# Two of six patch chunks go whole into the embedding product, and every engine's order changes

## The diff under test

Chunks 0 to 3 are split as before. Chunks 4 and 5 are neither rounded nor subtracted: for each tile one fp32 product of the loaded chunk takes the place of the three fp32r products, and waits only for the load. The normalised rows now lie over chunks 0 to 2, the softmax rows over chunks 2 and 3, and their transposes reach into chunk 4, so the first copy of transposed softmax rows waits until all tiles of the embedding have been kept. The lists of TensorE, ScalarE, VectorE and GpSimd have a new order; that of the transfer queue is the same. Only their beginnings are shown.

```diff
 PE_ORDER = _order("""
-patchA2 patchA3 patchA4 patchA5 patchB2 patchB3 patchB4 patchC2 patchC3 patchC4 norm0 patchB5 patchE0 qk0
-norm1 patchC5 v0 patchD2 patchD3 patchD4 qk1 patchD5 patchE1 rope0 norm2 patchE2 patchE3 v1 qk2 score0
-norm3 patchE4 rope1 shift0 patchE5 qk3 probT0 score1 v2 norm4 shift1 mix0 score2 rope2 probT1 shift2 qk4
...
+patchA2 patchA3 patchA4 patchA5 patchB2 patchC2 patchC3 patchB3 patchC4 patchC5 norm0 patchB4 patchB5 qk0
+norm1 patchE0 v0 patchD2 norm2 qk1 patchE1 patchD3 patchE2 rope0 patchD4 patchD5 qk2 v1 score0 patchE3
+patchE4 norm3 rope1 shift0 patchE5 qk3 score1 probT0 v2 shift1 norm4 mix0 score2 rope2 qk4 shift2 probT1
...
 ACT_ORDER = _order("""
-centre0 norm0 centre1 keep0 qk0 norm1 keep1 keep2 centre2 rms0 v0 qk1 norm2 rms1 v1 centre3 keep3 qk2
-norm3 exp0 rms2 keep4 centre4 qk3 probT0 exp1 v2 norm4 probT1 exp2 rms3 qk4 attnT0 exp3 probT2 v3 attnT1
...
+centre0 norm0 keep0 centre1 centre2 qk0 keep1 norm1 rms0 v0 keep2 qk1 norm2 centre3 rms1 qk2 keep3 v1
+norm3 exp0 rms2 centre4 keep4 qk3 probT0 exp1 v2 norm4 rms3 exp2 probT1 qk4 v3 attnT0 probT2 exp3 rms4
...
 DVE_ORDER = _order("""
-embed0 centre0 embed1 embed2 parts0 squares0 add0 rootms0 rms0 embed3 rope0 parts1 squares1 rootms1 rms1
-top0 parts2 rope1 squares2 embed4 top1 parts3 rootms2 rms2 top2 rope2 squares3 mix0 rootms3 add3 top3
...
+embed0 centre0 embed1 embed2 parts0 squares0 add0 rootms0 rms0 parts1 rope0 embed3 squares1 rootms1 rms1
+top0 parts2 rope1 squares2 embed4 top1 squares3 rootms2 rms2 parts3 rope2 top2 mix0 rootms3 add3 rms3
...
 POOL_ORDER = _order("""
-headeps0 root0 headeps1 root1 swap0 beta0 swap1 cut0 add1 load0 headeps2 root2 swap2 cut1 cut2 add2
-headeps3 load1 headeps4 swap3 bias0 cut3 root3 cut4 root4 load2 swap4 add4 cut5 reroot0 bias1 cut6 bias2
...
+bias0 root0 root1 headeps0 swap0 load0 beta0 headeps1 swap1 add1 cut0 headeps2 load1 root2 swap2 headeps3
+cut1 add2 cut2 load2 root3 swap3 cut3 root4 headeps4 cut4 swap4 add4 cut5 reroot0 bias1 cut6 reroot1
...
+SPLIT = 4
...
         minus_ident = sb("minus_ident", [P, P], f32r)
         x_room = xw_in[:].rearrange("p k n -> p (k n)")
-        prob = x_room[:, T:T + 2 * HEADS * VROW].rearrange("p (u n) -> p u n", u=2)
-        room = T + 2 * HEADS * VROW
+        room = T + NT * DIM
+        ln = x_room[:, T:room].rearrange("p (t n) -> p t n", t=NT)
+        prob = x_room[:, room:room + 2 * HEADS * VROW].rearrange("p (u n) -> p u n", u=2)
+        room += 2 * HEADS * VROW
         probT = x_room[:, room:room + 2 * GROUPS * ROWS].rearrange("p (u g n) -> p u g n", u=2, g=GROUPS)
+        room += 2 * GROUPS * ROWS
         rsum = sb("rsum", [P, 2, HEADS])
         attnT = sb("attnT", [P, KD, T])
-        room += 2 * GROUPS * ROWS
-        ln = x_room[:, room:room + NT * DIM].rearrange("p (t n) -> p t n", t=NT)
-        room += NT * DIM
         attn = x_room[:, room:room + 2 * DIM].rearrange("p (u h d) -> p u h d", u=2, d=HD)
...
 
 
-            pool.wait_ge(patch_lo, KP)
+            pool.wait_ge(patch_lo, SPLIT)
             probs = prob.rearrange("p u (h k) -> p (u h) k", k=VROW)
...
             nc.scalar.copy(rows_hi[:], rows_in[:]).then_inc(sel_hi_made, 1)
             nc.scalar.copy(sel[:], sel_in[:]).then_inc(sel_hi_made, 1)
-            for k in range(KP):
+            for k in range(SPLIT):
                 act.wait_ge(patch_in[k], 16)
...
                 act.wait_ge(stat_step, 2 * t + 2)
                 if t == 0:
-                    act.wait_ge(patch_lo, KP)
+                    act.wait_ge(patch_lo, SPLIT)
                 nc.scalar.activation(ln[0:n, t, :], ps[0:n, t, 0:DIM], ACT.Identity, bias=mv[0:n, 0, t, 0:1],
...
 
             def keep_probT(p):
+                if p == 0:
+                    act.wait_ge(h0_kept, NT)
                 if p >= 2:
...
             nc.vector.tensor_tensor(out=rows_lo[:], in0=rows_in[:], in1=rows_hi[:].bitcast(f32),
                                     op=ALU.subtract).then_inc(rows_lo_made, 1)
-            for k in range(KP):
+            for k in range(SPLIT):
                 dve.wait_ge(patch_hi, k + 1)
...
                 a, n = TILES[t]
                 pe.wait_ge(patch_lo, k + 1)
-                m = split_product(ps[0:n, t, 0:DIM], [(x_hi[:, k, a:a + n], w_lo[:, k, :]),
-                                                      (x_lo[:, k, a:a + n], w_hi[:, k, :])], False, k == KP - 1)
-                if k == KP - 1:
-                    m.then_inc(embedded[t], 1)
+                split_product(ps[0:n, t, 0:DIM], [(x_hi[:, k, a:a + n], w_lo[:, k, :]),
+                                                  (x_lo[:, k, a:a + n], w_hi[:, k, :])], False, False)
 
...
                               True, False)
 
+            def embed_whole(t, k):
+
+                a, n = TILES[t]
+                pe.wait_ge(patch_in[k], 16)
+                m = split_product(ps[0:n, t, 0:DIM], [(xw_in[:, k, a:a + n], xw_in[:, k, T:T + DIM])], False, k == KP - 1)
+                if k == KP - 1:
+                    m.then_inc(embedded[t], 1)
+
             def embed(t, k):
                 if t == NT - 1 and k == 0:
                     embed_rows(t)
-                embed_upper(t, k)
-                embed_lower(t, k)
+                if k < SPLIT:
+                    embed_upper(t, k)
+                    embed_lower(t, k)
+                else:
+                    embed_whole(t, k)
 
```

More of the change, by code:

```diff
@@ L90 @@
 PE_ORDER = _order("""
-patchA2 patchA3 patchA4 patchA5 patchB2 patchB3 patchB4 patchC2 patchC3 patchC4 norm0 patchB5 patchE0 qk0
-norm1 patchC5 v0 patchD2 patchD3 patchD4 qk1 patchD5 patchE1 rope0 norm2 patchE2 patchE3 v1 qk2 score0
-norm3 patchE4 rope1 shift0 patchE5 qk3 probT0 score1 v2 norm4 shift1 mix0 score2 rope2 probT1 shift2 qk4
-attnT0 score3 mix1 probT2 shift3 v3 attnT1 score4 mix2 rope3 probT3 proj0 shift4 attnT2 mix3 v4 score5
-probT4 rope4 attnT3 shift5 mix4 probT5 score6 mix5 attnT4 renorm0 shift6 proj1 attnT5 score7 probT6 proj2
@@ L96 @@
-shift7 mix6 probT7 renorm1 attnT6 mix7 renorm2 proj3 attnT7 ffn0 proj4 ffn1 ffn2 renorm3 ffn3 ffn4
-renorm4 ffn5 ffn6 ffn7 ffn8 down0 down1 ffn9 step0 ffn10 ffn11 step1 step2 step3 step4 step5""")
-ACT_ORDER = _order("""
-centre0 norm0 centre1 keep0 qk0 norm1 keep1 keep2 centre2 rms0 v0 qk1 norm2 rms1 v1 centre3 keep3 qk2
-norm3 exp0 rms2 keep4 centre4 qk3 probT0 exp1 v2 norm4 probT1 exp2 rms3 qk4 attnT0 exp3 probT2 v3 attnT1
-rms4 probT3 exp4 attnT2 v4 rescale0 probT4 exp5 probT5 attnT3 attnT4 exp6 renorm0 attnT5 probT6 exp7
@@ L102 @@
-rescale1 probT7 renorm1 rescale2 attnT6 renorm2 attnT7 gate0 hid0 rescale3 gate1 gate2 renorm3 hid1
-rescale4 gate3 hid2 renorm4 gate4 hid3 gate5 hid4 gate6 hid5 gate7 hid6 hid7 gate8 hid8 gate9 hid9 gate10
-gate11 hid10 hid11""")
-DVE_ORDER = _order("""
-embed0 centre0 embed1 embed2 parts0 squares0 add0 rootms0 rms0 embed3 rope0 parts1 squares1 rootms1 rms1
-top0 parts2 rope1 squares2 embed4 top1 parts3 rootms2 rms2 top2 rope2 squares3 mix0 rootms3 add3 top3
-mix1 parts4 rms3 squares4 top4 rope3 mix2 proj0 rootms4 mix3 rms4 top5 rope4 mix4 top6 mix5 cut7 proj1
@@ L109 @@
-top7 renorm0 proj2 mix6 renorm1 mix7 renorm2 proj3 up0 proj4 hid0 up1 renorm3 up2 hid1 up3 hid2 renorm4
-up4 hid3 up5 hid4 up6 hid5 hid6 up7 down0 up8 down1 hid7 up9 hid8 up10 hid9 hid10 up11 hid11 down2 down3
-down4""")
+patchA2 patchA3 patchA4 patchA5 patchB2 patchC2 patchC3 patchB3 patchC4 patchC5 norm0 patchB4 patchB5 qk0
+norm1 patchE0 v0 patchD2 norm2 qk1 patchE1 patchD3 patchE2 rope0 patchD4 patchD5 qk2 v1 score0 patchE3
+patchE4 norm3 rope1 shift0 patchE5 qk3 score1 probT0 v2 shift1 norm4 mix0 score2 rope2 qk4 shift2 probT1
@@ new lines @@
+v3 score3 mix1 attnT0 probT2 shift3 rope3 attnT1 mix2 score4 probT3 proj0 shift4 v4 score5 mix3 probT4
+rope4 shift5 attnT2 mix4 probT5 attnT3 score6 proj1 attnT4 shift6 mix5 renorm0 score7 attnT5 probT6 proj2
+shift7 mix6 renorm1 probT7 attnT6 mix7 renorm2 proj3 attnT7 ffn0 ffn1 proj4 ffn2 renorm3 ffn3 ffn4
+renorm4 ffn5 ffn6 ffn7 ffn8 ffn9 down0 down1 ffn10 ffn11 step0 step1 step2 step3 step4 step5""")
+ACT_ORDER = _order("""
+centre0 norm0 keep0 centre1 centre2 qk0 keep1 norm1 rms0 v0 keep2 qk1 norm2 centre3 rms1 qk2 keep3 v1
@@ new lines @@
+norm3 exp0 rms2 centre4 keep4 qk3 probT0 exp1 v2 norm4 rms3 exp2 probT1 qk4 v3 attnT0 probT2 exp3 rms4
+attnT1 probT3 exp4 v4 probT4 exp5 attnT2 attnT3 probT5 rescale0 attnT4 exp6 renorm0 attnT5 probT6
+rescale1 exp7 renorm1 probT7 rescale2 attnT6 renorm2 gate0 attnT7 hid0 gate1 rescale3 gate2 hid1 renorm3
+hid2 gate3 rescale4 gate4 renorm4 hid3 hid4 gate5 gate6 hid5 hid6 gate7 gate8 hid7 gate9 hid8 hid9 gate10
+hid10 gate11 hid11""")
+DVE_ORDER = _order("""
+embed0 centre0 embed1 embed2 parts0 squares0 add0 rootms0 rms0 parts1 rope0 embed3 squares1 rootms1 rms1
@@ L112 @@
+top0 parts2 rope1 squares2 embed4 top1 squares3 rootms2 rms2 parts3 rope2 top2 mix0 rootms3 add3 rms3
+top3 mix1 parts4 squares4 rope3 mix2 top4 rootms4 proj0 rms4 top5 mix3 rope4 mix4 cut7 top6 proj1 mix5
```

(10 more changed lines are left out.)

## The computation

```python
patches = x.reshape(B, C, 6, 16, 6, 16).transpose(0, 2, 4, 1, 3, 5).reshape(B, 36, 768)
h = concat([cls, einsum('bnd,ed->bne', patches, W) + b], 1) + pos_embed      # 592 x 256
qkv = einsum('bsc,oc->bso', layernorm(h), w_qkv)                             # 16 heads of 16
q, k = rope(head_norm(q)) * 16**-0.5, rope(head_norm(k))
h = h + einsum('bsc,oc->bso', softmax(q @ k.T) @ v, w_proj) + b_proj
n = layernorm(h)
h = h + (silu(n @ wg.T) * (n @ wu.T)) @ wd.T                                 # 768 hidden units
```

## Where the time went without the edit

| what | value |
|---|---|
| time, median of 2 runs | 89.75 us (89.62 to 89.89) |
| the profiled execution's own time | 89.98 us |
| span of its trace | 88.2 us |
| TensorE busy | 82.0 us, 93% of the span, 764 matrix instructions |
| VectorE busy | 60.2 us, 68% |
| ScalarE busy | 50.6 us, 57% |
| GpSimd busy | 48.3 us, 55% |
| granted TensorE clock in the profile | 1.0 throughout |

### Profiler output for the unedited kernel

How to read it: one execution, slowest core, us unless ns; L and a number is a source line. 1 busy time by engine, 2 the same in 40 slices (tenths; PEclk the granted TensorE clock), 3 DMA queues, 4 the chain that set the end, 5 groups by cost and what they waited for, 6 DMA issues and landing times.

```text
span 88.2 us, 2111 instructions
## 1 busy us (share of the span) xinstructions
PE 82.0 (93%) x764; PEld 66.8 (76%) x764; DVE 60.2 (68%) x131; ACT 50.6 (57%) x121; POOL 48.3 (55%) x75
## 2 busy tenths in 40 slices
PE   3999997999979999999999999998999999999960
PEld 1378987859566666874988688787889999999950
DVE  2144797908986992988988956885847888365540
ACT  5463862149744949658485484659578794335300
POOL 6996005979479899899999774077144000000000
PEclk9999999999999999999999999999999999999999
DMA  0999994000021494085249312300000000030004
GB/s 25 286 305 349 407 362 168 0 0 0 22 72 36 112 288 126 8 215 221 47 91 314 87 40 79 86 2 0 7 0 0 0 0 7 0 116 3 0 0 156
DMA packets 6225, 8.90 MB, mean 101 GB/s; under 512 B 3018, under 2 KB 4641, under 8 KB 6216
## 3 DMA queue, kind: packets, MB, share of 16 engines
q1 hardware_dynamic: 5784, 6.42, 22.5%
q0 software_dynamic: 432, 2.36, 9.5%
HBM read 7.38 MB, written 1.39 MB: 100 GB/s over the span
## 4 chain that ended last, share of the span: by engine, by line
PE 65%; POOL 8%; SPq 8%; DMA 7%; DVE 4%; ACT 2%; issue 2%; DVEq 0%; ACTq 0%; POOLq 0%
PE ps L731 40%; DMA mask<-in_maskT 7%; PE ps L858 6%; PE ps L906 6%; PE ps L884 5%; SPq L301 3%; POOL bT L367 3%; PE ps L824 3%; PE ps L871 2%; PE ps L789 2%; DVE part_a L280 2%; ACT xw_in L530 2%; SPq L303 1%; POOL part_b L414 1%; PE ps L918 1%
## 5 line engine op out<-in xcount | busy, mean ns | idle before, releaser
L731 PE MATMUL ps<-xw_lo,xw_hi 128*128 128x256 f32 (+1 forms) x30 | 9.1, 309 | 0.5 <-DVE xw_lo L567 0.5
L731 PE MATMUL ps<-wqk_in,lnT 128*128 128x512 f32 (+1 forms) x20 | 9.5, 595 | 0.0
L731 PE MATMUL ps<-xw_hi 128*128 128x256 f32 (+1 forms) x30 | 9.4, 354 | 0.0
L731 PE MATMUL ps<-xw_hi,xw_lo 128*128 128x256 f32 (+1 forms) x30 | 8.9, 300 | 0.0
L288 POOL TENSOR_TENSOR k_heads<-qkT,mask 128x592 f32<-128x592 f32 x7 | 8.2, 1172 | 1.0 <-DVE qkT L651 1.0
L567 DVE TENSOR_TENSOR xw_lo<-xw_in,xw_hi 128x848 fp32r<-128x848 f32 x6 | 6.2, 1043 | 3.1 <-ACT xw_hi L444 3.1
L672 DVE TENSOR_REDUCE top<-ps 102x16 fp32r<-102x592 f32 x8 | 6.1, 768 | 2.7 <-PE ps L858 2.6
L537 ACT CAST xw_hi<-xw_in 128x296 fp32r<-128x296 f32 x12 | 5.3, 438 | 4.5 <-DVE xw_in L707 4.5
L518 ACT ACTIVATE xw_in<-ps 102x592 f32<-102x592 f32 x8 | 5.5, 682 | 4.0 <-PE ps L871 4.0
L530 ACT COPY xw_in<-ps 120x306 f32<-120x306 f32 x16 | 5.8, 416 | 3.4 <-PE ps L884 3.2
L414 POOL TENSOR_TENSOR part_b<-qk_raw,rope_b 128x512 f32<-128x512 f32 (+1 forms) x5 | 6.9, 1386 | 1.4 <-ACT qk_raw L486 1.3
(11 more groups left out here) (96 smaller groups left out, 233.4 us busy)
## 6 DMA issues: line engine op xcount, KB each, us to landing
xw_in<-in_xwT SPq DMA_DIRECT2D x6, 424.0 KB, 6.3
v_rep<-v_dram SPq DMA_DIRECT2D x24, 33.8 KB
wg<-in_wgT POOLq DMA_DIRECT2D x1, 768.0 KB, 6.1
wu<-in_wuT POOLq DMA_DIRECT2D x1, 768.0 KB, 5.2
wd<-in_wdT POOLq DMA_DIRECT2D x1, 768.0 KB, 6.6
v_dram<-v_tok SPq DMA_DIRECT2D x4, 162.0 KB, 3.3
wqk_in<-in_wqkT SPq DMA_DIRECT2D x1, 512.0 KB, 8.5
out<-h SPq DMA_DIRECT2D x4, 128.0 KB, 1.7
```

The source lines that it names most:

```text
L731: m = nc.tensor.matmul(dst, lhs, rhs, start=first and i == 0, stop=last and i == len(steps) - 1)
```

## Forecast, written ahead of the run

The prediction took TensorE, busy for 93% of the span, to bound the kernel, so its work plus its waits count. It summed +0.7 us of work, -0.7 of waits and -0.5 of gaps to 89.2 us, range 88.1 to 90.4 us.

## Timing with the edit

The kernel now needs 5.6% more time.

The changed kernel takes 95.24 us (median of 11 executions, 94.29 to 96.04) against 89.93 us: a ratio of 1.0561, with a 95% interval of 1.0519 to 1.0603. It is 5.3 us slower by the medians and 5.0 us by the ratio. The profiled execution took 94.94 us, with a span of 93.1 us. Ratios here leave disturbed executions out, so a median can lie a little above what its ratio gives.

The account below looks back on a forecast made before the run.

Parts of the forecast that it names:

- The extra work of whole products: TensorE's work on ten pieces: whole 0.47 us against split 0.36, 1.1 us more, taken as 0.7 us.
- The shorter start: Start of tile A: TensorE's 0.5 us wait and a gap of some 0.2 us go; moments begin about 0.7 us earlier.
- The failed step: TensorE's 0.6 us wait for the first rotated tile stays, as its chain through GpSimd does not depend on the split.
- the way to the other side: Whole products cost the full 1.1 us, TensorE runs dry 1 us more before the first rotated tile: 91.0 us; over 2% slower: 0.07.
- The gaps that new orders were to fill: Later in the kernel, new orders use the earlier start to fill small gaps, worth perhaps 0.5 us.

## Afterwards

### Why the prediction was wrong

It said 89.2 us and no change by 2%; the kernel took 95.24 us, 5.0 us more by the ratio of 1.0561. The main cause: GpSimd's new order brings the first rotated tile 2.5 us late, TensorE stands idle for 3.4 us in front of it, and its clock then falls to half.

**The extra work of whole products: the sum right, the price not.** The prediction put 0.7 us on ten pieces (five tiles, two chunks): 0.47 us for a whole piece against 0.36 for a split one would have been 1.1 us, less 0.4 us for pieces that already stand between fp32 steps. Two whole pieces took 0.86 us at the full clock, 0.43 each: 0.07 more, an estimate of 0.7 in all, with no such deduction. Two misses of a term cancelled.

**The shorter start: right, but worth nothing.** It said that a 0.5 us wait goes and that tile A's moments come about 0.7 us earlier. In the trace the wait went, and the moments began at 13.40 instead of 14.21 us. (With the old orders kept, waits of that kind came to 1.1 us, and to 1.1 us also with one pair of GpSimd's steps exchanged, so that it goes is not sure.) The gain ended at the next meeting point. The first rotated tile hangs on GpSimd's tables, which are ready at about 18 us whatever the split does, so TensorE came to it 0.34 us earlier and waited longer.

**The failed step: that this wait stays as it was.** The prediction left the chain to the rotated tile at its old length, and gave its lengthening by the bias 1 us in the way to the other side, for 91.0 us (by its own terms 89.75 + 1.1 - 0.7 + 1.0, 91.15 us). The wait grew from 0.6 to 3.4 us. Putting GpSimd's old order back, and nothing else, brought the time from 95.24 us to a ratio of 1.0151 over the kernel before (91.3 us), with a wait of 2.0 us and the clock at 1.00 in the trace. So by the ratios GpSimd's order costs some 3.7 of the 5.0 us, the fall of the clock included. With GpSimd's new order and all six chunks split, four executions took 92.21 to 95.48 us. The tile came 2.48 us late by three terms:

- 0.57 us: GpSimd's part of tile A's rotary product ends later, 0.42 us of it because the bias stands ahead. The prediction had seen this one, and priced it at 1 us in its way to the other side.
- 0.83 us: a load issue of 0.79 us stands ahead of GpSimd's copy of the bias table, and VectorE's addition of the two rotary parts ended 0.55 to 0.57 us behind that copy in either order. With the two exchanged, the addition took 1.57 instead of 2.39 us.
- 1.09 us: tile B's swap (GpSimd's part of its rotary product) began as VectorE's small product for tile A's head scales did, and VectorE's product took 1.34 instead of 0.25 us. Held back behind that product, the swap stretched the next large one instead, from 0.69 to 1.74 us. Both stretches, 2.40 and 1.34 us, are there with all six chunks split as well: under GpSimd's new order neither needs a whole product. In the kernel before, that large product began 0.13 us ahead of the swap, and the swap took the delay.

The Trainium skill, "SBUF — State Buffer", section "SBUF: two separate sides", says that a VectorE operation with two SBUF inputs and a GpSimd operation that reads SBUF contend for an exclusive lock, which the first holder keeps for its whole instruction. The traces agree: 1.34 us against 0.25, ending 0.04 us behind the swap, and twice 1.74 us against 0.69, ending 0.55 us behind it, where the product itself ran.

**The term that was missing: the clock.** After the 3.4 us in which TensorE stood idle, its granted clock was 0.79 on average from 25 to 30 us and 0.87 from 30 to 35 us, with two whole products at 1.70 instead of 0.86 us, which is 1.2 GHz for 2.4. Idle time was counted in the prediction only as itself. With 14 unused products placed in the wait and all else as changed, the clock stayed at 1.00 in all four executions and the kernel took 92.87 us, a ratio of 1.0327: the fall of the clock cost 2.1 us by the ratios. The Trainium skill, "TensorE: Matmul & The Clock Gate", section "What's actually happening", says that an idle array falls to 1.2 GHz and returns to 2.4 GHz when it is busy again. The trace shows both.

**The gaps that new orders were to fill: not there.** The prediction took 0.5 us off for them. With whole products and all four old orders the ratio is 1.0135 (1.0074 to 1.0195); with only GpSimd's old order it is 1.0151 (1.0084 to 1.0217). The new orders of the other three engines brought nothing that shows.

**What is left, 1.2 us, comes with the whole products, even in the old orders.** In that kernel tile B's q/k rows come out earlier, its swap starts at 23.82 instead of 24.42 us, ahead of tile A's head-scale product, which takes 1.18 instead of 0.25 us. The tile is 1.15 us late, TensorE's wait is 2.3 instead of 0.6 us, and all behind it is later. The part of the change that lets tile A begin earlier seems to have made the kernel slower, by turning a race of 0.13 us the other way. No run kept the swap off both products, and none set the whole products apart from their new places in memory, so that these 1.2 us come back without the collision is argued, not shown.

### What to carry to other kernels

When a change gives the start of a kernel more speed, look for the next point where engines meet, and follow the late side of it: in both traces that was GpSimd, whose tables were ready at about 18 us with the split shortened or not. Before moving steps of GpSimd, list VectorE's operations with two SBUF inputs beside them and see which starts first and by how much; a margin of 0.1 us is none, and a hold behind one operation only hands the delay to the next. Count a TensorE wait of over 2 us at more than its length, by what may run at half clock behind it; here a 3.4 us wait cost 2.1 us more.

### What the runs showed of the hardware

- In the traces the clock stayed at 1.00 with waits of 2.0 us and 2.3 us, and fell with waits of 2.4, 3.0, 3.1 and 3.4 us. It is not the same in every execution: with GpSimd's old order one of four had a mean clock of 0.981 and took 93.73 us, the others 0.996 to 0.998 and 91.2 to 92.62 us; with all four old orders one of four had 0.981 and took 93.66 us, the others 1.000 and 90.76 to 91.4 us.
- The issue of a load by GpSimd stopped VectorE in one order and not in the other. Ahead of the copy it ran from 22.48 to 23.27 us, and the addition, ready at 22.64, did not run in it, for it ended only 0.57 us behind the copy. Behind the copy it ran from 23.55 to 24.35 us, and the addition ended within it, at 24.15 us, and a small product of two SBUF inputs ran at 24.07 us in 0.18 us. The same delay (2.39, 2.39 and 2.40 us) stands in the three other traces with the issue ahead. Why that case differs is open.
- A GpSimd operation also yields: where VectorE's product was first, the swap took 1.72 instead of 1.30 us.
